# Audio tower with a routed feed-forward layer on one core: the fp16 split of a block of rows moved to the even unit, ahead of that unit's sum

## The edit

In ScalarE's list the high half of a block's split goes from the odd unit to the even unit, behind the copy of the turned block, and the start of the next block's sum goes from the even unit to the odd unit. In VectorE's list the low half goes from the end of the odd unit to the even unit, between `low` of the next unit and this unit's sum. The block that is split in a pair of units is the same as before (t + 3), and so is the block that is turned (t + 2). No instruction is added or taken out.

```diff
@@ ScalarE, for u in range(NU): after high(u + 1)
                 if u % 2 == 0:
                     if t + AHEAD < NB:
                         copy_x(t + AHEAD)
-                    if t + 1 < NB:
-                        start_sum(t + 1)
-                elif t + AHEAD + 1 < NB:
-                    split_high(t + AHEAD + 1)
+                    if t + AHEAD + 1 < NB:
+                        split_high(t + AHEAD + 1)
+                elif t + 1 < NB:
+                    start_sum(t + 1)
@@ VectorE, for u in range(NU):
                 if u + 1 < NU:
                     low(u + 1)
+                if u % 2 == 0 and u // 2 + AHEAD + 1 < NB:
+                    split_low(u // 2 + AHEAD + 1)
                 accumulate(u)
-                if u % 2 == 1 and u // 2 + AHEAD + 1 < NB:
-                    split_low(u // 2 + AHEAD + 1)
```

## The program it belongs to

```python
# h: rows after the attention layer
probs = softmax(layernorm(h) @ Wr + br)
vals, idx = top_k(probs, 2)
cw = (one_hot(idx, 8) * vals[..., None]).sum(axis=1)
for e in range(8):                       # W1: 128x512, W2: 512x128
    y = relu(xf @ W1[e] + b1[e]) @ W2[e] + b2[e]
    acc = acc + cw[:, e:e+1] * y
out = h + acc
```

## The kernel as it stood

| | |
|---|---|
| median of 3 runs | 519.85 us (517.25 to 522.84) |
| profiled execution, its time and its span | 515.98 us, 514.2 us |
| mean granted TensorE clock | 0.805 |
| busy over the span: TensorE, VectorE, ScalarE | 76%, 59%, 44% |
| `split_high`, two tiles (ScalarE) | 0.68 us |
| `split_low`, two tiles (VectorE) | 0.60 us |
| `turn_x` (TensorE) | 0.40 us |
| `copy_x`; `start_sum` (ScalarE) | 0.59 us; 0.69 us |
| `high`, one unit (ScalarE); `low`, one unit (VectorE) | 1.19 us; 1.29 us |
| idle of TensorE just after a turn, to the next product | 0.53 us |

### One profiled run, no edit

One profiled execution on the slowest core, in us unless ns is written; L12 is line 12 of the kernel. 1 busy time (PEld: TensorE's weight loads), 2 busy tenths in 40 slices (PEclk: granted clock), 3 DMA queues, 4 the chain that ended last, 5 costly groups with the idle time before them and its releaser, 6 DMA issues.

```text
span 514.2 us, 12075 instructions
## 1 busy us (share of the span) xinstructions
PE 390.8 (76%) x3800; PEld 326.7 (64%) x3800; DVE 303.7 (59%) x928; ACT 224.6 (44%) x611; POOL 202.5 (39%) x216
## 2 busy tenths in 40 slices
PE   1679986988996610686778788787887899999992
PEld 1356774766765510475667577676775788888882
DVE  5765488988887493344635545445444466656662
ACT  1324484677665300443535344354443443334330
POOL 8985006466435666777771111011111131113020
PEclk9755685786675555689988888888888899999997
DMA  6200023441101114233432212122122232322210
GB/s 222 90 1 3 1 74 100 109 115 25 27 22 36 38 36 124 83 115 119 136 98 78 73 56 85 47 73 73 52 73 73 73 105 97 112 95 100 92 58 6
DMA packets 26231, 38.48 MB, mean 75 GB/s; under 512 B 6934, under 2 KB 11910, under 8 KB 26172
## 3 DMA queue, kind: packets, MB, share of 16 engines
q1 hardware_dynamic: 19324, 27.90, 15.9%
q0 software_dynamic: 6848, 9.81, 7.1%
HBM read 11.57 MB, written 6.41 MB: 35 GB/s over the span
## 4 chain that ended last, share of the span: by engine, by line
PE 56%; DVE 21%; issue 8%; ACT 7%; DMA 2%; POOL 2%; DVEq 2%; SPq 1%; ACTq 0%; POOLq 0%
PE ps_tok L1323 5%; PE ps_tok L1324 4%; PE ps_tok L1325 4%; DVE wg_sb L1058 4%; PE ps_norm L1342 3%; PE ps_norm L1343 3%; PE ps_sim L1342 3%; PE ps_sim L1347 3%; PE ps_sim L1343 3%; PE ps_norm L1347 3%; PE ps_qk L1323 3%; PE ps_qk L1325 3%; PE ps_qk L1324 3%; DVE xhl L1048 2%; DVE row L1079 2%
## 5 line engine op out<-in xcount | busy, mean ns | idle before, releaser
L543 POOL DMA_INDIRECT out<-row x47 | 46.3, 985 | 200.9 <-DVE row L1079 175.1
L1058 DVE SCALAR_TENSOR_TENSOR wg_sb<-ps_tok,wqkv_sb 128x512 f16<-128x512 f32 x74 | 49.0, 688 | 80.6 <-ACT wqkv_sb L751 80.4
L751 ACT ACTIVATE wqkv_sb<-ps_tok 128x512 f16<-128x512 f32 x74 | 44.0, 597 | 118.7 <-PE ps_tok L1325 118.7
L509 POOL DMA_INDIRECT rows<-row,pos x48 | 64.4, 1341 | 47.5 <-DVE pos L986 32.1
L1342 PE MATMUL ps_norm<-w2h,wqkv_sb 128*128 x300 | 69.6, 232 | 0.0
L1343 PE MATMUL ps_norm<-w2h,wg_sb 128*128 x300 | 69.3, 231 | 0.0
L1342 PE MATMUL ps_sim<-w2h,wqkv_sb 128*128 x300 | 69.1, 230 | 0.0
L1343 PE MATMUL ps_sim<-w2h,wg_sb 128*128 x300 | 69.0, 230 | 0.0
L1347 PE MATMUL ps_norm<-w2l,wqkv_sb 128*128 x300 | 68.8, 229 | 0.0
L1347 PE MATMUL ps_sim<-w2l,wqkv_sb 128*128 x300 | 68.5, 228 | 0.0
L751 ACT ACTIVATE wqkv_sb<-ps_qk 128x512 f16<-128x512 f32 x76 | 45.3, 597 | 48.2 <-PE ps_qk L1325 48.1
(11 more groups left out here) (257 smaller groups left out, 957.5 us busy)
## 6 DMA issues: line engine op xcount, KB each, us to landing
wraw<-w1s SPq DMA_DIRECT2D x75, 256.0 KB, 2.3
wraw<-in_L_ffn_W SPq DMA_DIRECT2D x4, 512.0 KB, 8.1
w1row<-in_L_ffn_W SPq DMA_DIRECT2D x4, 512.0 KB, 9.5
wraw<-in_L_ffn_W SPq DMA_DIRECT2D x8, 256.0 KB, 4.7
wqkv_sb<-in_L_attn_w_qkv SPq DMA_DIRECT2D x1, 768.0 KB, 4.6
rows<-row,pos POOLq DMA_INDIRECT x48, 3.4
row<-rows,gidx POOLq DMA_INDIRECT x47
out<-row POOLq DMA_INDIRECT x47, 2.3
```

What stands on the lines that cost most here:

```text
L509: pool.indirect_dma_start(rows, bass.IndirectOffsetOnAxis(ap=pos[:, b, j:j + 1], axis=0), row[0:TOK, NT * b + j, :], None).then_inc(sent, 16)
L543: pool.indirect_dma_start(out_rows, bass.IndirectOffsetOnAxis(ap=row[0:n, t, DEST:DEST + 1].bitcast(U32), axis=0), row[0:n, t, 0:D], None, ...
L751: act.activation(hhi[:, u % 3, at], HPS[u % 2][:, at], ACT.Relu).then_inc(h_high, 1)
L1058: dve.scalar_tensor_tensor(hlo[:, u % 3, at], HPS[u % 2][:, at], 0.0, hhi[:, u % 3, at], ALU.max, ALU.subtract).then_inc(h_low, 1)
```

## Timing with the edit

Change in run time: -8.8%.

| | before | after |
|---|---|---|
| median, same chip | 521.35 us (517.25 to 523.81, 4 runs) | 474.81 us (474.39 to 475.82, 4 runs) |
| ratio, 95% interval | | 0.912 (0.905 to 0.918) |
| span of the profiled execution | 514.2 us | 474.1 us |
| one pair of units with a turn, mean of 20 | 9.18 us | 7.18 us |

The change takes 46.5 us off the median, 9%; the forecast was 469 us. The profiled execution of before was one of its quicker ones, so the two traces differ by 40.1 us only.

A forecast was written before the change was run, and what follows sets the result against it. The prediction took TensorE to set the pace in the tile stage, stopping once per block. Its terms, 42 + 19 - 10 = 51 us saved, gave 469 us, between 455 and 486 us 8 times in 10.

The forecast's parts named there:

- The stop ahead of the turn: TensorE's wait ahead of the turn and the idle time behind it go from 21 blocks: 21 x 2.0 = 42 us.
- The clock comes back: TensorE's clock, 0.84 with turns, recovers for most pairs of units: 0.9 us per pair, 19 us in 21.
- The even unit's sum comes 0.7 us late: VectorE reaches the even unit's sum 0.7 us late; TensorE waits 0.5 us ahead of the odd unit's result: 10 us lost.
- The strongest way to the other side: New wait as long as the old, clock kept down: 0.3 us more per block, 526 us; slower by over 1%: 0.02.

## Afterwards

### Why the prediction was right, and which term was mis-sized

The main cause of the gain: in the kernel before, the low half of a block's split (the second of its two fp16 parts, made by VectorE) stood in VectorE's list behind the odd unit's sum (VectorE's addition of the unit's result into the rows), which waits for TensorE's last product, while TensorE's next step, the turn (the transposes of the split block), waits for that low half. TensorE drained once per block, that is once in each pair of an even and an odd unit. With ScalarE's part of the change alone, the low half still in that place, the kernel took 516.35 us, inside the spread of the kernel before (510.78 to 520.16 us); with the low half in the even unit it took 474.81 us.

1. *The stop ahead of the turn goes from 21 blocks, with the idle time behind it, 21 x 2.0 = 42 us.* Right in size. With TensorE at full clock in both, the kernel with the stop, filled with idle transposes, took 498.28 us and the one without it, whose low half stands behind the even unit's sum, 455.09 us: 43.2 us. In the traces 20 pairs of units with a turn took 162.67 and 124.36 us, so 38.3 us of the step lies there; what makes up the rest was not tried. The idle time behind the turn did not go altogether: it was 11.1 us in the kernel before (0.46 us a turn; the 0.53 us of the forecast was that of one block) and 4.1 us without the stop.

2. *The clock comes back, 19 us.* Right within the spread of the kernel before. Filling its stop with idle transposes, which keeps every wait, raised the granted clock, which had been between 0.83 and 0.98 in the 20 us windows from 240 to 400 us, to 1.00 (2.4 GHz) in all of them, and a pair of units with a turn went from 9.18 to 8.13 us. The time fell to 498.28 us, by 20.5 us from the median of seven runs of the kernel before and by 16.2 us from that of the shortest three. The Trainium skill describes a loop whose wait for a DMA, about 3 to 5 us in every round, lowers the clock again each time, so that every round starts slowly ("TensorE: Matmul & The Clock Gate", section "HAM oscillation — how this bites in real kernels"). This case's traces agree that a wait in every round can lower the clock, but here the wait was 1.5 us, and the clock fell in 12 of 17 pairs of units, not in all.

3. *The even unit's sum comes 0.7 us late and the odd unit's result waits 0.5 us for it, 10 us in all.* The result is TensorE's second group of products in a unit; it needs the accumulators that the sum of the unit before frees. The mechanism was right; this is the mis-sized term, half of what came. The wait measured 0.83 us in each of 21 blocks, and moving the low half behind the sum, with all else as in the changed kernel, gave 455.09 us instead of 474.81: 19.7 us. Two things were left out of the sum:
   - The two register loads of the sum stand in VectorE's list behind the low half, so they can't be done while VectorE waits for the high half. The profile has them as "issue" ahead of the sum, 9.9 us in 21 blocks between 220 and 370 us. With the loads ahead of the low half 0.2 us of it was left, the result's wait fell from 17.4 to 6.7 us, and the kernel took 469.14 us, 5.7 us less.
   - The idle time behind the turn, counted as gone in the first term, stays in part: 5.4 us in the changed kernel, 4.1 us with the sum first, 9.2 us with the loads first. It does not grow with the result's wait (17.4, 1.3 and 6.7 us in the same order), and what sets it was not tried. With the loads first the result's wait was down to 0.32 us a block, and the kernel was still 469.14 - 455.09 = 14 us slower than the one with the sum first. How these 14 us divide beyond the 6.7 - 1.3 = 5.4 us of waits and the 9.2 - 4.1 = 5.1 us behind the turn was not tried.

The three measured steps, -20.5 for the clock, -43.2 for the stop and +19.7 for the place ahead of the sum, are -44.0 us from 518.81 to 474.81 us; each starts where the one ahead of it ended, so that they add up is no check of them. The forecast was -19 - 42 + 10 = -51 us. The 9.7 us that the last term was short show as 5.8 us in the total, because the other two came out 2.7 us larger and the kernel before 1.0 us shorter than the 519.85 us of the forecast: with a spread of 10 us in that kernel, this is partly luck.

The strongest way to the other side, a new wait as long as the old one that also holds the clock down (526 us), did not come: the new wait is 0.83 us and the clock with it 1.00.

### What to carry to other kernels

In a pipeline of engines that each run a fixed list, look for a step that feeds the pacing engine and stands behind a step that itself waits for that engine: that pair drains the pipeline once per round. The waits in the profile name the feeding step (here the low half), and the engine's list shows what it stands behind. Move the feeding step up by a stage, but not ahead of the step that frees the pacing engine's next buffer: here the place one line further down would have been worth 19.7 us more. When a step is put ahead of another, count also the register loads that the second one does at its head.

### What the runs showed that was not expected

- In the kernel before the same stop did not lower the clock in every block. Between 247 and 404 us, 5 of its 17 pairs of units took 8.03 to 8.10 us at a granted clock of 1.00, as long as those with the stop filled (8.13 us), and 12 took 9.65 to 10.01 us at 0.82 or 0.83. Two neighbours (windows as above, the clock third from the end):

```profile
302.41:310.44 8.03, 6.11 (x84) 5.45 (x82) 4.32 (x11) 4.03 (x10) 1.96 (x2) 1.00 0.24 84
310.44:320.09 9.65, 7.72 (x84) 6.52 (x82) 4.41 (x11) 4.03 (x10) 1.96 (x2) 0.82 0.20 70
```

  So a pair with a lowered clock takes some 1.6 us longer than one without. No run shows why it falls in one pair and not in the next. In the changed kernel, with 0.83 us of waiting and 0.26 us of idle time behind the turn in each 7.18 us, it was 1.00 in every 20 us window from 240 us to 460 us.
- The time of the kernel before varied by 13 us between runs (510.78 to 523.81 us), that of the changed kernel by 1.4 us. In the series of seven, the three shortest runs had a granted clock of 0.814 to 0.848 over the span and the four longest 0.793 to 0.810, which fits the clock as the cause; it was not tried.
- Idle time that the profile puts down to "issue" is not fixed: 0.41 us ahead of the sum vanished with two register loads moved, and the one behind the turn went from 5.4 to 9.2 us with no change in TensorE's list.
